# Reordering the second attention of a fused layer: last unit before the norm, key steps spread over units

## Chip, cores and metric

One core of one Trainium2 chip. The metric is the device time of one execution in microseconds (us); a comparison is a ratio of such times, measured in alternation on the same chip.

## The reference, cut to what matters

`x` is (4, 256, 128): 1024 tokens of 128 features, which lie as 8 tiles of 128 tokens by 128 features, two tiles to a batch entry. The result is `x + ffn(cond(x))`.

```
# cond: attention A (16 heads of 64, one shared key/value head, bias, mask, one null key), then layernorm
xn = layernorm(x, g_in); q = xn @ Wq; k, v = split(xn @ Wkv)
y  = layernorm(softmax(q k^T + bias) v @ Wo, g_out)
# ffn: attention B (8 query heads, 2 key/value heads of 128), then a mixture of 8 experts (2 used per token)
xn = rms(y, g1)
q, k, v = xn @ qgroup(w_q).T, xn @ qgroup(w_k).T, xn @ qgroup(w_v).T
k = rope(qgroup(k)); q = rope(q); v = qgroup(v)
h  = y + softmax(causal(q k^T / sqrt(128))) v @ qgroup(w_o).T
hn = rms(h, g2)
out = x + h + sum_e rw[:, e] * (silu(hn @ qgroup(w1[e]).T) * (hn @ qgroup(w3[e]).T)) @ qgroup(w2[e]).T
```

`qgroup` rounds groups of 128 numbers to 16 levels: maximum, minimum, scale, base, a product with the inverse scale, two rounding passes and a product with the scale. The weights are rounded on the chip, and so are the keys and values of attention B.

## The kernel before, in words

Every engine has its own program, written out by hand; semaphores (`ev("name")`) order the engines against each other, and within an engine the written order is the order of execution. A step that waits holds up all that stands behind it on its engine. SP and ACT also issue DMAs, each into a queue of its own.

**Start.** SP loads both halves of `x`, then `Wkv`, `Wq`, the mask and the weights of attention B, `Wo` last. ACT's queue loads `g_in`, the null key, two bias blocks and the small vectors (`nb_b`, `vn_b`, `vn_c` twice, `gout_b`). DVE takes the statistics of half 0 and half 1 of `x` (L816, L819), and only then normalises half 0 (L826); PE turns the tiles and multiplies.

**Attention A** (about 20 to 138 us): 8 pairs of heads, 4 units each.

**Attention B** (about 170 to 278 us): 16 units `n` = 0 to 15. A unit is two heads, two batch entries and one of the two token tiles of an entry: even `n` has the later tile (256 keys), odd `n` the earlier one (128 keys). What each engine does in turn `n`, in this order:

- PE: `turn_b(n-3)` (transposes of probabilities, L1530), first query product of head `n+4` (L1500, L1501), `scores_b(n)` (L1515, L1517), second query product, `mix_b(n-3)` (L1549), then in turns 3, 7, 11 `turn_keys` (L1484). From turn 12 on there are no query products, and `o_tile` (L1555) takes their place. The two query products share one PSUM bank with each other and with the turned keys, so that each waits for DVE or ACT to empty it.
- DVE: `turned_copy_b(n-3)` (L1077; only units with bank 5), `rope_q` (`qa`, L1051), `rowmax_b(n)` (L1063), `rope_q` (`qb`), `invert_b(n-1)`, and then what the table `between` has for the turn.
- ACT: `turned_copy_b(n-3)` (bank 4), `mix_copy_b(n-4)` (L699), `exps_b(n-1)` (L683), with `scale_kv` (L646), `dequantise_kv` (L654) and `copy_keys` (L659) in some turns.
- POOL: `normalise_b(n-1)` (L409), `rope_sum` (L404), and in turns 2, 6, 10 `key_products` (L434, L437) and `key_sum` (L446).

The keys and values lie in four blocks (two heads by two halves of the tokens). Block (0, 0) is made before turn 0. Each other block passes through `kv_max`, `kv_min` with seven small steps for the levels (L906 to L913), `scale_kv` on ACT, `kv_low`, `kv_ints` on DVE, `dequantise_kv` on ACT, `key_products` and `key_sum` on POOL, `turn_keys` on PE and `copy_keys` on ACT. The turned keys must be there before the next query product (turns 4 and 8) or score (turn 12).

From turn 10 DVE also rounds the first experts' weights: `max13(0)`, `min13(0)` with `levels_c`, `low13(0)` in turn 12 (it waits for POOL's `scale13(0)`), `ints13(0)` in turn 13 (SP waits for it before the next expert load), `max2(0)` in turn 14, `min2(0)` in turn 15.

**Tail of B.** PE: `turn_b(13)`, `mix_b(13)`, `turn_b(14)`, `mix_b(14)`, turn of the gate weights, `turn_x("rms2", 0, 0)` (L1469), `turn_b(15)`, `mix_b(15)`, then a wait for all 16 mix copies, `turn13` (L1629), a wait for the turned norm rows (`hn_ready`), `logits` (L1651), four `o_tile`. On ACT the square sums of the first half (L612) come ahead of `mix_copy_b(13)` and `turned_copy_b(14)`, and `transposed_copy` ahead of `mix_copy_b(15)`. On DVE `normalise_rms("rms2", 0)` (L985) comes ahead of `turned_copy_b(15)`.

**Experts** (278 us to the end): 56 units of `hidden` and `down`. In the first few, the second half of the norm is made: square sums (ACT), root (POOL), then on POOL one sum `hx = y + x` over all 1024 columns (L487), `scale2(1)`, `scale13(1)`; on DVE `normalise_rms("rms2", 1)`, `levels_c(1)`.

## Time and profile before

| | |
|---|---|
| median of 3 executions | 415.72 us (414.42 to 418.10) |
| profiled execution, whole time | 415.52 us |
| its span, first to last instruction | 413.8 us |
| outside the span | 1.72 us |
| PE busy | 354.8 us (86%) |
| DVE busy | 308.7 us (75%) |
| ACT busy | 238.8 us (58%) |
| POOL busy | 159.1 us (38%) |
| mean granted TensorE clock | 0.984 of 2.4 GHz |

The span is that of the profiled execution, one of many. Busy times are sums over stages that have different limits: attention A, attention B and the experts are to be read apart.

### The profile page before, as it was taken

What the parts mean: (1) busy time and instruction counts of PE and PEld (TensorE: products, weight loads), DVE (VectorE), ACT (ScalarE), POOL (GpSimd) and SP (SyncE); (2) the same over time, 40 slices, a digit from 0 to 9 for tenths busy, and PEclk for the clock granted to TensorE, in tenths of its full rate; (3) what the DMA queues carried; (4) which work ended last, traced back from release to release, by engine and by line L of the source; (5) the groups of instructions that cost most, each with busy time, mean ns of one, the idle gap of its engine ahead of it and who ended that gap; (6) DMA issues with size and microseconds to landing.
All of it is one profiled execution on the core that took longest, in us unless ns stands there. A gap on an engine that the chain in (4) does not pass through costs nothing.

```text
span 413.8 us, 7595 instructions
## 1 busy us (share of the span) xinstructions
PE 354.8 (86%) x2626; PEld 282.5 (68%) x2626; DVE 308.7 (75%) x824; ACT 238.8 (58%) x744; POOL 159.1 (38%) x139
## 2 busy tenths in 40 slices
PE   1979898989999887577989887979799899999996
PEld 0556565656668865356767776859687687888885
DVE  3598999976762469685776775678889989895654
ACT  1369797979984436456756633556456346446331
POOL 5035464546553143568573783250620220300000
PEclk9999999999999999898989998999999999999999
DMA  6601011011100110000000012003102100000000
GB/s 205 184 28 39 14 33 34 15 40 27 40 14 2 57 33 1 2 0 0 2 0 1 2 44 77 13 19 118 44 11 80 44 2 2 0 2 3 0 26 27
DMA packets 19577, 13.28 MB, mean 32 GB/s; under 512 B 2250, under 2 KB 18644, under 8 KB 19540
## 3 DMA queue, kind: packets, MB, share of 16 engines
q1 hardware_dynamic: 14308, 9.52, 7.7%
q10 hardware_dynamic: 5232, 3.29, 2.8%
q8 instruction: 21, 0.34, 0.3%
q14 instruction: 16, 0.13, 0.1%
HBM read 12.27 MB, written 0.52 MB: 31 GB/s over the span
## 4 chain that ended last, share of the span: by engine, by line
PE 44%; DVE 21%; POOL 14%; issue 11%; ACT 7%; DMA 1%; DVEq 0%; SPq 0%; ACTq 0%; POOLq 0%
PE ps L1698 4%; DVE px L869 4%; PE ps L1690 4%; POOL qrT L404 3%; PE ps L1353 3%; PE ps L1371 3%; PE ps L1665 3%; POOL px L409 3%; PE ps L1555 3%; PE ps L1669 3%; PE ps L1335 2%; PE ps L1666 2%; PE ps L1670 2%; POOL px L378 2%; PE ps L1317 2%
## 5 line engine op out<-in xcount | busy, mean ns | idle before, releaser
L378 POOL TENSOR_TENSOR px<-px,rec 128x1024 f32<-128x1024 f32 (+1 forms) x32 | 47.0, 1470 | 63.8 <-DVE rec L882 63.8
L762 ACT ACTIVATE oT<-ps,weight_stat 128x512 f32<-128x512 f32 x56 | 38.3, 686 | 49.4 <-PE ps L1666 49.2
L520 ACT ACTIVATE px<-px,negm 128x129 f32<-128x129 f32 (+1 forms) x128 | 56.6, 448 | 10.0 <-DVE negm L877 10.0
L1240 DVE SCALAR_TENSOR_TENSOR oT<-ps,weight_stat,oT 128x512 f32<-128x512 f32 x56 | 41.7, 748 | 20.8 <-ACT oT L762 17.2
L869 DVE CUSTOM_DVE_ANT_0 px<-ps,bias 128x128 f32<-128x128 f32 (+1 forms) x128 | 37.9, 351 | 4.4 <-PE ps L1335 3.7
L409 POOL TENSOR_TENSOR px<-px,rec 128x1024 f32<-128x1024 f32 (+1 forms) x16 | 25.2, 1576 | 36.7 <-DVE rec L1069 36.6
L1371 PE MATMUL ps<-pt,v_sb 128*64 128x128 f32 x384 | 28.0, 280 | 8.7 <-DVE pt L890 5.8
L1371 PEld LDWEIGHTS ps<-pt,v_sb 128*64 128x64 f32 x384 | 20.6, 136 | 20.4 <-DVE pt L890 11.5
L1549 PE MATMUL ps<-pt,kv_sb 128*128 128x256 f32 x96 | 28.4, 440 | 5.3 <-DVE pt L1077 3.2
L890 DVE COPY pt<-ps 128x512 f32<-128x512 f32 x32 | 21.8, 680 | 14.6 <-PE ps L1353 14.6
L1353 PE MATMUL ps<-identf,px 128*128 128x128 f32 x192 | 27.5, 279 | 5.1 <-POOL px L378 5.1
L1353 PEld LDWEIGHTS ps<-identf,px 128*128 128x128 f32 x192 | 21.1, 141 | 13.8 <-issue 9.1
L1515 PE MATMUL ps<-kT,qrT 128*128 128x128 f32 (+1 forms) x128 | 29.9, 356 | 0.3 <-ACT kT L659 0.3
L1549 PEld LDWEIGHTS ps<-pt,kv_sb 128*128 128x128 f32 x96 | 20.8, 222 | 10.4 <-issue 3.0
L683 ACT ACTIVATE px<-ps,negm 128x256 f32<-128x256 f32 (+1 forms) x64 | 26.2, 443 | 2.4 <-DVE negm L1063 2.4
L1335 PE MATMUL ps<-kT,qT 64*128 64x256 f32 (+1 forms) x256 | 26.1, 324 | 0.0
L404 POOL TENSOR_TENSOR qrT<-qa,qb 128x512 f32<-128x512 f32 x16 | 20.3, 1272 | 10.9 <-DVE kv_sb L1038 5.2
L520 ACT ACTIVATION_READ_ACCUMULATOR px<-px,negm 128x1 f32 x128 | 24.4, 191 | 0.0
L1515 PEld LDWEIGHTS ps<-kT,qrT 128*128 128x128 f32 x128 | 20.6, 195 | 5.5 <-issue 1.0
L1063 DVE TENSOR_REDUCE negm<-ps 128x4 f32<-128x1024 f32 (+1 forms) x16 | 15.2, 953 | 10.7 <-PE ps L1517 10.7
L1335 PEld LDWEIGHTS ps<-kT,qT 64*128 64x128 f32 x256 | 20.9, 189 | 1.3
L692 ACT ACTIVATE pt<-ps 128x512 f32<-128x512 f32 x12 | 7.1, 595 | 24.1 <-PE ps L1530 24.1
(238 smaller groups left out, 936.1 us busy)
## 6 DMA issues: line engine op xcount, KB each, us to landing
wraw<-in_L_ffn_w SPq DMA_DIRECT2D x12, 192.0 KB, 2.6
bias<-in_fside_16xSxS ACTq DMA_DIRECT2D x8, 256.0 KB, 2.7
bias<-in_fside_16xSxS ACTq DMA_DIRECT2D x8, 128.0 KB, 2.2
k_rot<-in_L_ffn_w SPq DMA_DIRECT2D x2, 448.0 KB, 3.2
kv_sb<-in_L_ffn_w SPq DMA_DIRECT2D x2, 448.0 KB, 3.5
kv_sb<-in_L_ffn_w SPq DMA_DIRECT2D x4, 192.0 KB, 3.1
x_sb<-in_x SPq DMA_DIRECT2D x2, 256.0 KB, 4.6
wq_full<-in_L_cond_Wq SPq DMA_DIRECT2D x1, 512.0 KB, 7.0
```

The lines of the kernel that those rows point to most:

```text
L378: pool.tensor_tensor(px[u][:, :, 0:W], px[u][:, :, 0:W], rec[u][:].unsqueeze(2).to_broadcast([P, 4, W]), ALU.mult).then_inc(s_norm, 1)
L404: pool.tensor_tensor(qrT[p % 3][:, hd, :], qa[f % 2][:], qb[f % 2][:], ALU.add).then_inc(ev("q_summed"), 1)
L409: pool.tensor_tensor(px[u][:, :, 0:W], px[u][:, :, 0:W], rec[u][:].unsqueeze(2).to_broadcast([P, 4, W]), ALU.mult).then_inc(ev("normalised ...
L520: ins = act.activation(px[u][:, k, 0:W + 1], px[u][:, k, 0:W + 1], ACT.Exp, bias=negm[u][:, k:k + 1], scale=-1.0, accum_out=sums[u][:, k:k ...
L762: act.activation(gate[n % NBUF], ps[:, 2 * (n % 2), :], ACT.Silu, scale=st[n // (2 * FG) % 2][:, 2, s:s + 1]).then_inc(ev("gate_ready"), 1)
L869: ins = dve.tensor_tensor_reduce(px[u][:, n, 0:W], ps[:, 2 * k + hd, b2 * W:(b2 + 1) * W], bias_sb[i][:, hd, :], -1.0, -MASKED, ALU.add, A ...
L1240: dve.scalar_tensor_tensor(out=up[n % NBUF], in0=ps[:, 2 * (n % 2) + 1, :], scalar=st[n // (2 * FG) % 2][:, 2, FG + s:FG + s + 1], in1=gat ...
L1335: ins = pe.matmul(ps[:, 2 * k + hd, b2 * W:(b2 + 1) * W], qT[r, t * P:(t + 1) * P], keys[r, b * N:b * N + W], start=False, stop=(b2 == 1), ...
L1353: ins = pe.transpose(ps[:, bank, (n % 4) * P:(n % 4 + 1) * P], px[u][:, hd * 2 + b2, jt * P:(jt + 1) * P], identf[:])
L1371: ins = pe.matmul(ps[hd * DH:(hd + 1) * DH, 6, at * P:(at + 1) * P], v_sb[:, t, :], pt[u % 2][:, blk(i, hd, b2, jt), :], start=(jt == 0), ...
L1515: pe.matmul(ps[:, bank, c0:c0 + W], qrT[n // 2 % 3][:, hd, t * P:(t + 1) * P], kT[:, kv, b * N:b * N + W], start=True, stop=False)
L1549: ins = pe.matmul(mixed[:, :, b2, :], kv_sb[:, t, KVH + kv, :], probs[:, :, b2, jt, :], start=(jt == 0), stop=(jt == i))
```

## The change

It has five parts.

1. Loads at the start: the second half of `x` goes from second place in SP's queue to first place in ACT's. `nb_b` and `vn_b` go ahead of the bias blocks on ACT's queue. `vn_c` (twice) and `gout_b` go to the end of SP's loads with a semaphore of their own, `late_small_in`. DVE waits for two small loads instead of five before the null scores; ACT waits for the late ones before its first exponentials, DVE before the gain of the first layernorm.
2. Key steps of B: on DVE each of `kv_ints(1,0)`, `kv_max(0,1)`, `kv_min(0,1)`, `kv_max(1,1)` and `kv_min(1,1)` goes one turn later, and `kv_low` with `kv_ints` go together into turns 5 and 9. On ACT `scale_kv` goes from turns 3 and 7, ahead of the exponentials, to turns 4 and 8, behind them; `dequantise_kv` goes one turn later.
3. First experts' weights on DVE: `max2(0)` goes from turn 14 to turn 12, `low13(0)` from 12 to 13, `ints13(0)` from 13 to 14.
4. Tail of B: PE turns and mixes unit 15 before it turns the norm rows; DVE copies unit 15 before it normalises the rows; ACT takes the squares behind `turned_copy_b(14)`, and copies the mix of unit 15 before it copies the turned rows.
5. POOL: `hx = y + x` is split into two halves, both ahead of the root of the second half's squares.

```
@@ sync
-            sp.dma_start(x_sb[:, T // 2:T, :], tiles_of_x[:, T // 2:T, :]).then_inc(ev("second_half_of_x"), 16)
             sp.dma_start(wkv_sb[:], Wkv).then_inc(s_wkv, 16)
...
             sp.dma_start(wo_sb[:], Wo.rearrange("(c p) d -> p c d", p=P)).then_inc(s_wo, 16)
+            for dst, src in ((vn_c[0:DH, :], cond[1].rearrange("(d o) -> d o", o=1)),
+                             (vn_c[DH:P, :], cond[1].rearrange("(d o) -> d o", o=1)),
+                             (gout_b[:], g_out.partition_broadcast(P))):
+                sp.dma_start(dst, src).then_inc(ev("late_small_in"), 16)
@@ gpsimd
+            def residual(half):
+                hs = slice(half * 4, half * 4 + 4)
+                pool.wait_ge(ev("rms2_y"), half + 1)
+                pool.tensor_tensor(hx[:, hs, :], y_sb[:, hs, :], x_sb[:, hs, :], ALU.add).then_inc(ev("hx_ready"), 1)
             split("hn_ready", 0, "hn_split")
+            residual(0)
+            residual(1)
             root_of_squares("rms2", 1)
-            pool.tensor_tensor(hx, y_sb[:], x_sb[:], ALU.add).then_inc(ev("hx_ready"), 1)
             scale2(1)
@@ scalar
+            act.dma_start(x_sb[:, T // 2:T, :], x.rearrange("b (i p) d -> p (b i) d", p=P)[:, T // 2:T, :]).then_inc(ev("second_half_of_x"), 16)
...
+            for dst, src in ((nb_b[:], null_bias.partition_broadcast(P)),
+                             (vn_b[:], cond[1].partition_broadcast(P))):
+                act.dma_start(dst, src).then_inc(s_small, 16)
             for i in (1, 0):
...
-            for dst, src in ((nb_b[:], null_bias.partition_broadcast(P)),
-                             (vn_b[:], cond[1].partition_broadcast(P)),
-                             (vn_c[0:DH, :], cond[1].rearrange("(d o) -> d o", o=1)),
-                             (vn_c[DH:P, :], cond[1].rearrange("(d o) -> d o", o=1)),
-                             (gout_b[:], g_out.partition_broadcast(P))):
-                act.dma_start(dst, src).then_inc(s_small, 16)
...
+            act.wait_ge(ev("late_small_in"), 48)
             pair(0)
@@ scalar, loop over units of B
-                if n in (3, 7):
-                    scale_kv(n // 7, 1)
                 if n:
                     exps_b(n - 1)
-                if n in (1, 5, 9):
-                    dequantise_kv(*{1: (1, 0), 5: (0, 1), 9: (1, 1)}[n])
+                if n in (4, 8):
+                    scale_kv(n // 8, 1)
+                if n in (2, 6, 10):
+                    dequantise_kv(*{2: (1, 0), 6: (0, 1), 10: (1, 1)}[n])
...
-            square_sums("rms2", 0)
             mix_copy_b(last - 2)
             turned_copy_b(last - 1)
+            square_sums("rms2", 0)
             mix_copy_b(last - 1)
...
+            mix_copy_b(last)
             act.wait_ge(ev("rms2_turned"), 1)
             transposed_copy(0, 0, g2_c, "hn_ready")
-            mix_copy_b(last)
@@ vector
-            between = {0: [(kv_low, 1, 0), (kv_ints, 1, 0)], 1: [(kv_max, 0, 1)], 2: [(kv_min, 0, 1)], 3: [(kv_low, 0, 1)], 4: [(kv_ints, 0, 1)],
-                       5: [(kv_max, 1, 1)], 6: [(kv_min, 1, 1)], 7: [(kv_low, 1, 1)], 8: [(kv_ints, 1, 1)]}
+            between = {0: [(kv_low, 1, 0)], 1: [(kv_ints, 1, 0)], 2: [(kv_max, 0, 1)], 3: [(kv_min, 0, 1)], 5: [(kv_low, 0, 1), (kv_ints, 0, 1)],
+                       6: [(kv_max, 1, 1)], 7: [(kv_min, 1, 1)], 9: [(kv_low, 1, 1), (kv_ints, 1, 1)]}
...
                 if n == 12:
+                    max2(0)
+                if n == 13:
                     low13(0)
-                if n == 13:
+                if n == 14:
                     ints13(0)
-                if n == 14:
-                    max2(0)
...
             turned_copy_b(last - 1)
+            turned_copy_b(last)
             normalise_rms("rms2", 0)
-            turned_copy_b(last)
             low2(0)
@@ tensor
             pe.wait_ge(ev("exp_b"), UNITS_B)
-            turn_x("rms2", 0, 0)
             turn_b(last)
             mix_b(last)
+            turn_x("rms2", 0, 0)
             pe.wait_ge(ev("mix_copied_b"), 4 * PAIRS_B)
```

## Rows read from the trace of the kernel before

**Rows 1.** Windows: us, busy per engine (count), granted TensorE clock, DMA share, GB/s.
```profile
219.00:241.00 22.00, 19.43 (x116) 15.78 (x114) 17.23 (x23) 12.64 (x52) 12.89 (x11) 1.00 0.01 1
...
190.00:192.00 2.00, 2.00 (x6) 1.56 (x5) 1.25 (x3) 1.46 (x8) 1.89 (x3) 0.50 0.00 0
```

**Rows 2.** Timeline of the start: start, duration, instruction, idle time before it and releaser.
```profile
4.33 0.87 DVE L816 BATCH_NORM_STATS2 stats<-x_sb 128x6 f32<-128x128 f32 x4 [4.33 <-DMA x_sb<-in_x]
...
7.02 0.87 DVE L816 BATCH_NORM_STATS2 stats<-x_sb 128x6 f32<-128x128 f32 x4 [1.53 <-DMA x_sb<-in_x]
...
8.26 1.11 DVE L826 TENSOR_SCALAR xh<-x_sb,mv,rstd 128x128 f32<-128x128 f32 x4
...
12.23 0.38 SPq L295 DMA_DIRECT2D wo_sb<-in_L_cond_Wo  x1
...
21.97 0.51 ACT L520 ACTIVATE px<-px,negm 128x257 f32<-128x257 f32 x1 [3.93 <-DVE negm L877]
```

**Rows 3.** DMA issues: tile, queue, count, size, us from issue to landing.
```profile
wo_sb<-in_L_cond_Wo SPq DMA_DIRECT2D x1, 512.0 KB, 6.6
...
k_rot<-in_L_ffn_w SPq DMA_DIRECT2D x1, 448.0 KB, 3.1
```

**Rows 4.** Timeline of attention B, turns 1 to 3, single engines.
```profile
178.98 0.50 PE L1500 MATMUL ps<-x_hi,wqrT 128*128 128x512 f32 x1 [1.04 <-DVE qa L1051]
...
185.33 1.20 DVE L1009 TENSOR_REDUCE ps<-kv_sb 128x8 f32<-128x1024 f32 x1
...
189.31 0.53 PE L1500 MATMUL ps<-x_hi,wqrT 128*128 128x512 f32 x1 [1.91 <-DVE qa L1051]
...
190.07 3.37 PE L1549 MATMUL ps<-pt,kv_sb 128*128 128x256 f32 x8
...
190.46 1.27 POOL L446 TENSOR_TENSOR k_rot<-k_rot,wq_full 128x512 f32<-128x512 f32 x1
...
193.27 0.60 PE L1484 MATMUL ps<-identf,k_rot 128*128 128x128 f32 x4
```

**Rows 5.** Timeline of PE in turns 5, 7 and 11 of attention B.
```profile
201.90 0.50 PE L1500 MATMUL ps<-x_hi,wqrT 128*128 128x512 f32 x1 [0.43 <-DVE qa L1051]
...
213.29 0.61 PE L1500 MATMUL ps<-x_hi,wqrT 128*128 128x512 f32 x1 [1.90 <-DVE qa L1051]
...
236.57 0.50 PE L1500 MATMUL ps<-x_hi,wqrT 128*128 128x512 f32 x1 [1.23 <-DVE qa L1051]
```

**Rows 6.** Timeline around turn 13 of attention B: SP, DVE and PE.
```profile
240.47 0.35 SPq L271 DMA_DIRECT2D k_rot<-in_L_ffn_w  x1
...
247.19 2.85 DVE L1119 SCALAR_TENSOR_TENSOR wraw<-wraw,weight_stat 128x1792 f32<-128x1792 f32 x1 [2.09 <-POOL wraw L415]
...
250.86 3.54 PE L1549 MATMUL ps<-pt,kv_sb 128*128 128x256 f32 x8 [2.43 <-DVE pt L1077]
```

**Rows 7.** Timeline of the tail of attention B: PE and DVE.
```profile
271.94 1.99 PE L1549 MATMUL ps<-pt,kv_sb 128*128 128x256 f32 x8 [1.20 <-ACT pt L692]
...
272.35 2.29 DVE L985 TENSOR_SCALAR xh<-y_sb,rstd 128x128 f32<-128x128 f32 x4 [0.88 <-POOL rstd L350]
...
278.13 0.96 PE L1629 MATMUL ps<-identb,i 128*128 128x128 bf16 x14 [0.75 <-ACT oT L699]
278.92 1.01 PE L1651 MATMUL ps<-wgT,xnT 128*128 128x8 f32 x8
```

**Rows 8.** Timeline of DVE at 147 us, then POOL, DVE and PE at 292 us.
```profile
147.22 0.87 DVE L985 TENSOR_SCALAR xh<-y_sb,rstd 128x128 f32<-128x128 f32 x4 [2.79 <-POOL rstd L350]
...
292.32 2.36 POOL L487 TENSOR_TENSOR wq_full<-y_sb,x_sb 128x1024 f32<-128x1024 f32 x1
...
292.45 2.90 DVE L985 TENSOR_SCALAR xh<-y_sb,rstd 128x128 f32<-128x128 f32 x4
...
294.90 0.83 PE L1469 MATMUL ps<-identf,xh 128*128 128x128 f32 x4 [0.99 <-DVE xh L985]
...
297.53 0.50 PE L1669 MATMUL ps<-x_hi,w13T_even 128*128 128x512 f32 x1 [1.33 <-DVE oT L1240]
```

More of the change, by code:

```diff
@@ L841, in _ @@
             dve.wait_ge(s_pe0, 11)
-            dve.wait_ge(s_small, 16 * 5)
+            dve.wait_ge(s_small, 16 * 2)
             m0(dve.scalar_tensor_tensor(out=snull[:], in0=ps[:, 6, 0:T * HA].rearrange("p (t h) -> p t h", h=HA),
@@ L1027, in normalise_output @@
                 link(ins)
+                dve.wait_ge(ev("late_small_in"), 48)
                 dve.tensor_tensor(y_sb[:, hs, :], xh[:, hs, :], gout_b[:].unsqueeze(1).to_broadcast([P, 4, D]),
@@ L1247, in add_expert @@
                 if q == 0 and e == 0:
-                    dve.wait_ge(ev("hx_ready"), 1)
+                    dve.wait_ge(ev("hx_ready"), 2)
                 if e:
```

## The prediction, made before the result was known

> **What bounds the kernel now.** I read the windows by stage first, to find where PE is slow, then the timelines of attention B engine by engine, and last the chain of waits at both ends of that stage. PE is the busiest engine, and outside attention B it is nearly always busy. In attention B it is not. Two things are to be seen there. First, PE stands idle, each time behind DVE: 1.91 us in turn 3 [rows 4], 1.90 us in turn 7 [rows 5], 2.43 us in turn 13 [rows 6]. Second, each of these three is followed by a stretch at half clock: the window 190 to 192 us has a granted clock of 0.50, PE busy all through it [rows 1], and eight mixing matmuls take 3.37 us there and 3.54 us in turn 13 [rows 4, 6], where the same eight take 1.99 us elsewhere [rows 7]. An idle time of 1.23 us in turn 11 [rows 5] lies in a stretch whose clock stayed at 1.00 [rows 1]. So a stall of about 2 us on DVE costs PE about 3.5 us. What DVE did in each: in turns 3 and 7 it came late out of a key minimum and its level steps, begun at 185.33 us in turn 2 [rows 4]; in turn 13 it sat 2.09 us waiting for POOL and then 2.85 us in `low13(0)`, while the copy of unit 10 that PE needed stood behind it [rows 6].
>
> **The change part by part.** All terms are in the times of the profiled execution, 415.52 us as a whole.
>
> Start. DVE takes the statistics of half 0 at 4.33 us, waits 1.53 us, and takes those of half 1 at 7.02 us; it normalises nothing before 8.26 us [rows 2], and all that follows hangs on that. With the second half first in ACT's queue, both halves share the bandwidth from the start. At best half 0 still lands at 4.33 us and half 1 in its shadow. DVE then needs 0.87 us for half 0 and about 0.4 us to combine it (7.02 + 0.87 to 8.26, rounded up), so that half 1 starts at 5.6 us: a gain of 1.4 us. If half 0 is held up by its neighbour to 5 us, the gain is 0.7; if half 1 comes as late as now, 0. I take 0.8, range 0 to 1.4.
>
> The Trainium skill ("DMA: Bandwidth & Descriptors", section Issuing engines are not separate DMA queues) says that DMAs from SP and ACT end on the same 16 engines, and that issuing from several saves only the sequencer's issue time. No run here shows it yet; by it this term would be about half, and the sum 0.3 us smaller.
>
> The late small loads now stand behind `Wo`, which was issued at 12.23 us and took 6.6 us [rows 2, 3], so they land from about 18.8 us on, 20 at the latest if three short transfers add a microsecond. ACT waits for them ahead of its first exponentials, at 21.97 us [rows 2] less the gain, say 21. That costs nothing; the cover is the 1 to 2 us between, and beyond it each microsecond late costs one. DVE's own wait for them, ahead of the first layernorm's gain, comes after attention A.
>
> Turn 1. `kv_ints(1,0)` leaves the place ahead of `qa`, on which PE waited 1.04 us [rows 4]. It now follows `invert_b(0)` while PE does scores, so PE and, through the scores, POOL's key sum in turn 2 come 1.0 us earlier.
>
> Turn 3. The minimum with its levels goes behind the work PE waits for. The mix then starts some 1.9 us earlier and at full clock (1.4 us less). That would bring `turn_keys` 3.3 us forward, but the key sum on POOL ends at 190.46 + 1.27 = 191.73 us, and `turn_keys` now starts at 193.27 us [rows 4]. So POOL becomes the releaser and 1.5 us is the gain, with an idle time of about 1.5 us left in front of `turn_keys`.
>
> Turn 7. The same stall, 1.90 us and a cold mix [rows 5], the same key sum behind it: 1.5 us.
>
> Turns 5 and 9. DVE leaves out a pass (`kv_ints` of turns 4 and 8) ahead of the copy and `qa` for which PE waited 0.43 us [rows 5], once in each: 0.9 us for the two.
>
> What takes up the moved steps: the minimum runs in turns 3 and 7 while PE waits for the keys; `scale_kv` in turns 4 and 8 runs while ACT waits for the next transposes; `kv_low` and `kv_ints` together take 2.4 us (two passes like the minimum's 1.20 [rows 4]) in turns 5 and 9 and push `qa` to a few tenths of a microsecond before PE needs it. That last cover is thin; without it 0.3 us goes in each. `dequantise_kv` comes a turn later, but POOL needs it only after the next normalising and rope sum, about 4 us later. Sum of the units: 1.0 + 1.5 + 1.5 + 0.9 = 4.9 us, range 1.5 (two cold stretches and the thin cover gone) to 5.5 (turn 2 gains from turn 1 as well).
>
> Turns 12 to 15. `max2(0)` takes the place of `low13(0)`. Its load is issued at 240.47 us [rows 6] and takes 3.1 us [rows 3], so it is there at 243.6 us; DVE comes to it at about 245. It is one pass of about 1.1 us, and waits for nobody, so the copy of unit 10 is ready before PE has ended the scores. The idle 2.43 us goes, and with it the half clock, 3.54 - 1.99 = 1.55 us [rows 6, 7]: 4.0 us. `low13(0)` in turn 13 stands behind that copy, and PE asks for DVE's next copy some 4 us later, after a mix and an `o_tile`; 2 to 2.9 us fit in. `ints13(0)` ends nearly 5 us later, and SP's next expert load with it, which DVE first reads behind the logits, at 278.92 us now [rows 7]. Range 2.4 (the idle time alone) to 4.2.
>
> Tail. PE waits 1.20 us for ACT's copy of unit 14 [rows 7], because the square sums (about 1.2 us) and a mix copy are ahead of it; without the squares 0.65 goes. The turn of the norm rows leaves the place ahead of unit 15, another 1.0: the mix copies, for which `turn13` waits at 278.13 us, are ready 1.7 us earlier. But the norm rows come only 1.2 us earlier: the squares are taken later, the normalising now stands behind DVE's copy of unit 15, and its four steps, 2.29 us beside POOL's `scale2(0)` [rows 7] and 0.87 us alone [rows 8], still meet that product. The logits at 278.92 us [rows 7] need these rows. So the next wait is the norm, and I take 1.2, range 0 to 1.7.
>
> The halves of `hx`. POOL's sum of 2.36 us lies beside the second normalising on DVE, which takes 2.90 us there [rows 8] and 0.87 us without such a neighbour. Moved ahead of the root, the halves run while ACT takes the squares; `residual(1)` adds a wait for the second half's output sum, and behind it on POOL stand the root, `scale2(1)` and `scale13(1)`; it must end before ACT's squares do, with about 1 us to spare. DVE gains 2.0 us. PE waits 0.99 us for the rows and 1.33 us for the next product of gate and up [rows 8], 2.3 in all: I take 1.9, range 1.0 to 2.3. `residual(0)` may delay the routing steps by up to its own 1.2 us, and DVE has half a microsecond of slack there; that is in the range.
>
> Sum: 0.8 + 4.9 + 4.0 + 1.2 + 1.9 = 12.8 us. 415.52 - 12.8 = 402.7 us. The profiled execution is 0.2 us below the median, so that is the forecast for the median too.
>
> **The rivals.**
>
> The clock falls again. In turns 3 and 7 PE still waits about 1.5 us for the keys. Idle times of 1.23 us left the clock alone, 1.90 us lowered it [rows 1, 5]; 1.5 lies between. Price 1.4 us each: 404.1 with one, 405.5 with both. For it: nearer to neither. Against: turn 11, which has no key minimum ahead of it, already goes as turns 3 and 7 would.
>
> The keys are the bound. If the key chain on POOL starts as late as now, because the units' pace doesn't improve in turn 1, the units give nothing, and 4.9 us stay: 407.6. For it: POOL's chain is what is late next. Against: in turn 3 the keys lay ready 1.5 us before PE turned them.
>
> Turn 12 still stalls. The change would not do there what it says if `max2(0)` waits for its load as `low13(0)` waited for POOL. From 3.5 us of delay on, nothing is gained there: 406.7. Against: the load's row.
>
> Slower. ACT's new wait. All exponentials of attention A stand behind three transfers at the end of SP's queue. The price is one to one beyond about 21 us; it decides only if they land after 34 us, and makes the kernel slower by over 1% from 38 us on: 420 us or more. Against: the transfer ahead of them landed at 18.8.
>
> **How the numbers follow.** Forecast 402.7: 0.55. Clock falls: 0.25. Keys are the bound: 0.10. Turn 12 stalls: 0.07. Slower: 0.03. The range takes the rivals but the last, with the bounds of the terms: all at their best give 1.4 + 5.5 + 4.2 + 1.7 + 2.3 = 15.1, so 400.4; the forecast's terms with the units and the start at nothing give 408.4. I say 400.4 to 408.4. The runs shown spread over 0.9%, so 1% (411.4) is what can be told from no change; every case but the last lies below that. Faster 0.95, same 0.03, slower 0.02.
>
> **What would show it.** DVE's second statistics at 5 to 6 us instead of 7. In turns 3 and 7 no idle time on PE of more than 0.5 us behind `qa`, the eight mixing matmuls at about 2 us, and an idle time of about 1.5 us in front of `turn_keys`, released by POOL's key sum. In turn 13 no idle time in front of the mix. In the tail, the logits waiting for ACT's copies of the norm rows. The second normalising at about 0.9 us. It is wrong if PE's idle times reappear behind `kv_low` and `kv_ints` in turns 6 and 10, if the granted clock still dips, or if what attention B gains is lost in the experts, whose matmuls and loads I take to shift as a block.

## The result: 401.1 us, and the profile after

| | before | after |
|---|---|---|
| median (range) | 416.39 us (414.42 to 418.10), 4 executions | 401.10 us (400.81 to 403.56), 4 executions |
| ratio, 95% interval | | 0.9647 (0.9588 to 0.9706) |
| profiled execution, its span | 415.52, 413.8 us | 400.81, 399.1 us |
| mean granted clock of TensorE | 0.984 | 0.995 |

The profiled executions differ by 14.71 us, where 12.8 was forecast; the median lies inside the range given. To see which term made the difference, the span is cut at instructions that both traces have. Each line is the time between two of them, as the difference of two start times in the PE timeline:

| stretch, and the prediction's terms in it | before | after | gain | forecast |
|---|---|---|---|---|
| start of the span to the first score of attention B (start) | 170.68 | 168.11 | 2.57 | 0.8 |
| to the first `turn_keys` of the units, turn 3 (turns 1 and 3) | 22.59 | 19.86 | 2.73 | 2.5 |
| to `turn_keys` of turn 7 (turn 5 and turn 7) | 23.98 | 21.95 | 2.03 | 1.95 |
| to `turn_keys` of turn 11 (turn 9) | 22.56 | 21.94 | 0.62 | 0.45 |
| to the first `o_tile`, turn 12 | 4.52 | 4.51 | 0.01 | 0 |
| to the logits (turns 12 to 15 and tail) | 34.59 | 29.71 | 4.88 | 5.2 |
| to the second `turn13` (halves of `hx`) | 29.85 | 28.01 | 1.84 | 1.9 |
| to the end of the span | 105.03 | 105.01 | 0.02 | 0 |

Seven of eight stretches came within 0.35 us of the forecast. The start gave three times its term.

**Start, after.** The timeline of DVE, then of ACT, in the changed kernel (start, duration, instruction, idle time before it and its releaser):

```profile
4.00 0.87 DVE L825 BATCH_NORM_STATS2 stats<-x_sb 128x6 f32<-128x128 f32 x4 [4.00 <-DMA x_sb<-in_x]
...
5.06 0.84 DVE L825 BATCH_NORM_STATS2 stats<-x_sb 128x6 f32<-128x128 f32 x4
...
6.71 1.12 DVE L835 TENSOR_SCALAR xh<-x_sb,mv,rstd 128x128 f32<-128x128 f32 x4 [0.35 <-POOL rstd L353]
8.05 1.12 DVE L835 TENSOR_SCALAR xh<-x_sb,mv,rstd 128x128 f32<-128x128 f32 x4 [0.22 <-POOL rstd L353]
...
19.57 0.51 ACT L528 ACTIVATE px<-px,negm 128x257 f32<-128x257 f32 x1 [4.26 <-DMA gout_b<-in_L_cond_g_out]
```

Against [rows 2]: the second statistics wait for nothing, 1.96 us earlier than before, and the first half isn't held up by its neighbour. The second normalising takes 1.12 us. And the first exponentials wait for `gout_b`, which the prediction had counted as covered.

**Units, after.** The timeline of PE in turns 3 and 7, with POOL's two ends of the key chain:

```profile
183.92 0.51 PE L1510 MATMUL ps<-x_hi,wqrT 128*128 128x512 f32 x1 [0.45 <-DVE qa L1061]
...
184.49 1.89 PE L1559 MATMUL ps<-pt,kv_sb 128*128 128x256 f32 x8
187.97 0.63 PE L1494 MATMUL ps<-identf,k_rot 128*128 128x128 f32 x4 [1.59 <-POOL k_rot L449]
...
183.81 1.28 POOL L437 TENSOR_TENSOR k_rot<-kv_sb,cs_tok 128x512 f32<-128x512 f32 x1
...
186.56 1.26 POOL L449 TENSOR_TENSOR k_rot<-k_rot,wq_full 128x512 f32<-128x512 f32 x1
...
205.88 0.50 PE L1510 MATMUL ps<-x_hi,wqrT 128*128 128x512 f32 x1 [0.32 <-DVE qa L1061]
...
209.92 0.63 PE L1494 MATMUL ps<-identf,k_rot 128*128 128x128 f32 x4 [1.58 <-POOL k_rot L449]
```

These answer to [rows 4, 5]. The waits for `qa` of 1.91 and 1.90 us are 0.45 and 0.32, the eight mixing matmuls take 1.89 us instead of 3.37, and PE waits 1.59 us in front of `turn_keys`, for POOL's key sum: the new wait that was forecast, at its size.

**Turns 12 to 15, tail and `hx`, after.** DVE and PE in turn 13, then PE, DVE and POOL in the tail and in the first expert units:

```profile
242.32 2.00 DVE L1129 SCALAR_TENSOR_TENSOR wraw<-wraw,weight_stat 128x1792 f32<-128x1792 f32 x1
...
240.52 1.97 PE L1559 MATMUL ps<-pt,kv_sb 128*128 128x256 f32 x8
...
259.56 1.97 PE L1559 MATMUL ps<-pt,kv_sb 128*128 128x256 f32 x8 [0.83 <-DVE pt L1087]
...
262.91 1.38 DVE L994 TENSOR_SCALAR xh<-y_sb,rstd 128x128 f32<-128x128 f32 x4
...
264.93 0.95 PE L1639 MATMUL ps<-identb,i 128*128 128x128 bf16 x14 [0.25 <-ACT oT L708]
266.08 1.06 PE L1661 MATMUL ps<-wgT,xnT 128*128 128x8 f32 x8 [0.20 <-ACT x_hi L629]
...
276.54 1.28 POOL L492 TENSOR_TENSOR wq_full<-y_sb,x_sb 128x512 f32<-128x512 f32 x1 [7.77 <-DVE y_sb L1169]
...
279.79 0.88 DVE L994 TENSOR_SCALAR xh<-y_sb,rstd 128x128 f32<-128x128 f32 x4
...
282.86 0.50 PE L1679 MATMUL ps<-x_hi,w13T_even 128*128 128x512 f32 x1 [0.83 <-DVE oT L1250]
```

The mix of unit 10 has neither an idle time ahead of it (2.43 us in [rows 6]) nor a cold clock, and `low13(0)`, a turn later, waits for nobody. The logits wait 0.20 us for ACT's copies of the norm rows, as forecast for the tail ([rows 7] is before). The second normalising takes 0.88 us instead of 2.90 [rows 8], since POOL's half sum is over at 277.82.

### The profile page after: what moved, and what is told of

It is laid out like the page before. It is cut to its first block, busy times and chain, and to the rows that moved or that the text cites. A ratio compares the mean times of both kernels' runs of the same rounds, so it can differ in the third digit from the quotient of the medians.

```text
span 399.1 us, 7598 instructions
## 1 busy us (share of the span) xinstructions
PE 348.9 (87%) x2626; PEld 278.8 (70%) x2626; DVE 304.1 (76%) x824; ACT 238.5 (60%) x744; POOL 160.2 (40%) x140
## 4 chain that ended last, share of the span: by engine, by line
PE 30%; POOL 9%; DVE 8%; issue 7%; ACT 2%; DVEq 0%; POOLq 0%; ACTq 0%
PE ps L1708 4%; PE ps L1700 4%; POOL qrT L407 3%; POOL px L412 3%; PE ps L1675 3%; PE ps L1679 3%; PE ps L1559 3%; PE ps L1680 2%; PE ps L1676 2%; PE ps L1705 2%; PE ps L1525 2%; PE ps L1565 2%; DVE oT L1250 1%; POOL wq_full L440 1%; PE ps L1540 1%
## 5 line engine op out<-in xcount | busy, mean ns | idle before, releaser
L381 POOL TENSOR_TENSOR px<-px,rec 128x1024 f32<-128x1024 f32 (+1 forms) x32 | 47.0, 1468 | 57.3 <-DVE rec L891 57.3
L412 POOL TENSOR_TENSOR px<-px,rec 128x1024 f32<-128x1024 f32 (+1 forms) x16 | 26.9, 1680 | 25.8 <-DVE rec L1079 25.8
L1559 PE MATMUL ps<-pt,kv_sb 128*128 128x256 f32 x96 | 23.9, 384 | 2.5 <-DVE pt L1087 1.6
L1073 DVE TENSOR_REDUCE negm<-ps 128x4 f32<-128x1024 f32 (+1 forms) x16 | 15.3, 956 | 10.0 <-PE ps L1527 10.0
L1559 PEld LDWEIGHTS ps<-pt,kv_sb 128*128 128x128 f32 x96 | 17.6, 189 | 6.3 <-ACT pt L701 2.0
L1327 PE MATMUL ps<-xnT,wq_full 128*128 128x512 f32 x32 | 18.7, 667 | 0.0
```

Of the source, the lines that this page charges most:

```text
L381: pool.tensor_tensor(px[u][:, :, 0:W], px[u][:, :, 0:W], rec[u][:].unsqueeze(2).to_broadcast([P, 4, W]), ALU.mult).then_inc(s_norm, 1)
L412: pool.tensor_tensor(px[u][:, :, 0:W], px[u][:, :, 0:W], rec[u][:].unsqueeze(2).to_broadcast([P, 4, W]), ALU.mult).then_inc(ev("normalised ...
L1559: ins = pe.matmul(mixed[:, :, b2, :], kv_sb[:, t, KVH + kv, :], probs[:, :, b2, jt, :], start=(jt == 0), stop=(jt == i))
```

## Experiments

Each was timed against the kernel before on the same chip; the numbers of the kernel after are those above.

### Each part undone in the changed kernel

Five kernels, each the changed one with one part put back as in the kernel before: the start, the key steps, the order of `low13`, `ints13` and `max2`, the tail, the sum `hx`. The edits are the parts of the diff, backwards. The first and the fourth, for instance:

```
             sp.dma_start(x_sb[:, 0:T // 2, :], tiles_of_x[:, 0:T // 2, :]).then_inc(s_x, 16)
+            sp.dma_start(x_sb[:, T // 2:T, :], tiles_of_x[:, T // 2:T, :]).then_inc(ev("second_half_of_x"), 16)
...
-            act.wait_ge(ev("late_small_in"), 48)
...
```

```
...
+            turn_x("rms2", 0, 0)
             turn_b(last)
             mix_b(last)
-            turn_x("rms2", 0, 0)
```

> The changed kernel with its loads at the start as before; all else as changed. Theory (the parts add up): ACT's first exponentials come 2.4 us later, at about 22.0 us, everything behind them shifts as a block, and the time is about 2.5 us above the changed kernel's, 403.6 us. Rival (the first attention takes up a shift of its start): the exponentials are late by 2.4 us, but the first scores of attention B by under 1 us, and the time is within 1 us of 401.1 us.

> The changed kernel with the key steps of attention B on DVE and ACT as before; all else as changed. Theory: the idle times of 1.9 us on PE behind the key minimum come back in turns 3 and 7, with a granted clock of about 0.5 behind each and eight mixing matmuls in about 3.3 us; attention B is 5.4 us longer up to the scores of unit 12; time about 406.5 us. Rival (PE would wait for the keys anyway): the stalls are back, but the keys come no later than in the changed kernel, and it is under 2 us.

> The changed kernel with the first experts' weight steps in turns 12 to 14 as before. Theory: DVE waits for POOL in turn 12, the copy of unit 10 is late, PE idles about 2.4 us in turn 13 and its next mix runs at half clock in about 3.5 us; 4.0 us longer, about 405.1 us. Rival (the stall only moves the wait): what PE loses in turn 13 it gains at the end of attention B, where DVE's chain of levels sets the pace; under 2 us.

> The changed kernel with the tail of attention B (last unit, squares, norm rows) as before. Theory: 1 us longer (0.8 to 1.2), about 402.2 us; PE's wait in front of the mix of unit 14 is 1.2 us again, and the first experts' turn waits for the mix copies. Rival (the norm rows were the bound in either order): no difference beyond 0.3 us.

> The changed kernel with one whole sum of y and x on POOL behind the root, as before. Theory: DVE's second normalising takes 2.9 us instead of 0.88 beside it, PE waits 1 us for the rows and 1.3 us for the next product; 1.9 us longer, about 403.0 us. Rival (DVE has slack there): the steps take 2.9 us but the experts' products are not late; under 0.5 us.

| undone | median (range) | ratio to before (95%) | what the part is worth: its ratio less 0.9647, of 416.4 us | forecast term |
|---|---|---|---|---|
| start | 404.59 (404.08 to 405.72) | 0.9724 (0.9697 to 0.9751) | 3.2 | 0.8 |
| key steps | 406.03 (405.79 to 407.44) | 0.9736 (0.9690 to 0.9782) | 3.7 | 4.9 |
| `low13`, `ints13`, `max2` | 407.74 (404.18 to 407.80) | 0.9758 (0.9699 to 0.9816) | 4.6 | 4.0 |
| tail | 403.11 (401.90 to 404.16) | 0.9667 (0.9619 to 0.9715) | 0.8 | 1.2 |
| `hx` | 406.35 (402.93 to 407.12) | 0.9718 (0.9649 to 0.9788) | 3.0 | 1.9 |

The five add up to 15.3 us, and the whole change gave 14.7 (3.53% of 416.4). But each number is uncertain by about 3 us either way: the agreement of the sums is no proof that no part's gain is absorbed by another, and the tail's 0.8 can't be told from nothing by these times.

The medians also mix executions with different clocks. The record has the mean granted clock of each. Of the changed kernel three executions took 400.8 to 401.2 us at 0.995 and one 403.56 us at 0.981; with `hx` whole again, one took 402.93 us at 0.996 and three 405.6 to 407.1 us at 0.977 to 0.983. The kernels with `low13` and with `hx` undone came out 2.6 and 3.4 us above what was expected (405.1 and 403.0 us); the one execution of each at the higher clock took 404.18 and 402.93. If only the executions with the highest clock of each kernel are compared with the three at 0.995, the parts are worth 3.3 (start), 5.0, 3.2, 1.0 and 1.95 us, 14.5 in all; for `low13` and `hx` that is a single execution each.

The stretches of the traces size the parts better. With the start undone, all stretches from the first `turn_keys` on are those of the changed kernel to 0.02 us: the first score of B comes 3.58 us later, and the span ends 4.1 us later. With the key steps undone, the three stretches from the first score to `turn_keys` of turn 11 take 70.01 us instead of 63.75, 6.3 more, where 5.4 was expected. With `low13` ahead again, the stretch from the first `o_tile` to the first `turn13` grows from 28.56 to 32.59 us, 4.03; its stall is back in PE's line of turn 13:

```profile
245.81 2.80 PE L1559 MATMUL ps<-pt,kv_sb 128*128 128x256 f32 x8 [2.44 <-DVE pt L1087]
```

With the tail undone, the stretch to the logits grows by 0.82. With `hx` whole again, `logits` to the second `turn13` takes 31.29 us, 3.28 more: 1.84 of it is what the stretch had before, and about 1.4 a lowered clock (the windows 286 to 290 and 290 to 294 us have 0.73 and 0.84).

With the start undone, the start came out slower than in the kernel before by 0.85 us (first exponentials at 22.82 us instead of 21.97). 0.73 of that is in four products on PE, which took 3.56 us there and 2.83 us in the kernel before. Their shortest, median and longest (ns), in the kernel before and in this one:

```profile
L1423 PE MATMUL ps<-xnT,wkk x4: 593/879/1061, 13.7 to 15.9; 128*128 128x512 f32 x4
L1430 PE MATMUL ps<-xnT,wkk x4: 1001/1061/1061, 13.8 to 16.3; 128*128 128x512 f32 x4
```

It goes with the clock. The traces' records of the granted clock begin, at 1.00, at 15.56 us before and at 17.14 us here; a window ahead of the first record reads 1.00 because nothing is recorded there. Products that end before the first record take 1.06 us and those behind it 0.59. In the changed kernel the record begins at 12.56 us, and the four take 2.56 us. A further 0.49 us is lost here in the stretch behind the first score of B, where the window 170 to 174 us has a clock of 0.50. So of the 4.1 us by which this span is longer than that of the changed kernel, 1.5 lie where the clock was lower for longer (1.00 in the four products and 0.49). Why the clock rose later than before, with PE's first product only 0.11 us later, is not shown.

### Where the start's gain comes from

Three kernels, all from the kernel before. The first has only the second half of `x` moved to the head of ACT's queue:

```
-            sp.dma_start(x_sb[:, T // 2:T, :], tiles_of_x[:, T // 2:T, :]).then_inc(ev("second_half_of_x"), 16)
...
+            act.dma_start(x_sb[:, T // 2:T, :], x.rearrange("b (i p) d -> p (b i) d", p=P)[:, T // 2:T, :]).then_inc(ev("second_half_of_x"), 16)
             act.dma_start(gin_c[:], g_in.rearrange("(d o) -> d o", o=1)).then_inc(ev("gain_in"), 16)
```

> The kernel before with one edit: the second half of x goes first in ACT's queue; the small loads stay on ACT's queue behind the bias blocks. Theory (own queue): the second half lands at about 4.5 us instead of 7.0, the normalising of half 0 starts at about 6.7 us instead of 8.3, and the first exponentials come at about 20 us; time about 414 us. Rival (only the issue time is saved): the second half lands 0.5 us earlier, and the start gains 0.5 us. Second question: if POOL's bias masks still run beside the normalising of half 1, its four steps take 1.8 us and 0.7 us of the start's 2.4 us are not gained; if they take 1.1 us, all of it is.

The second leaves the loads and moves POOL's masking of the bias behind the normalising of `x`:

```
+            pool.wait_ge(s_dve0, 26)
             mask_bias(0, 1)
             mask_bias(0, 0)
```

> The kernel before with one added wait: POOL puts the mask on the first two bias blocks only when DVE has normalised all of x; loads as before. Theory (POOL's mask beside DVE's normalising costs 0.7 us of the start): the four normalising steps of half 1 take 1.1 us instead of 1.83, and PE's first product and the first exponentials come about 0.7 us earlier. Rival (it was the late second half alone): the steps still take 1.8 us, or PE starts no earlier. The whole time moves by under 1 us, which the clock of one look cannot tell; the verdict is in the trace.

The third was made after the result of the first: it has its move, and besides takes `vn_c` and `gout_b` from ACT's queue to the end of SP's.

```
             sp.dma_start(wo_sb[:], Wo.rearrange("(c p) d -> p c d", p=P)).then_inc(s_wo, 16)
+            for dst, src in ((vn_c[0:DH, :], cond[1].rearrange("(d o) -> d o", o=1)),
+                             (vn_c[DH:P, :], cond[1].rearrange("(d o) -> d o", o=1)),
+                             (gout_b[:], g_out.partition_broadcast(P))):
+                sp.dma_start(dst, src).then_inc(ev("late_small_in"), 16)
...
-                             (vn_c[0:DH, :], cond[1].rearrange("(d o) -> d o", o=1)),
-                             (vn_c[DH:P, :], cond[1].rearrange("(d o) -> d o", o=1)),
-                             (gout_b[:], g_out.partition_broadcast(P))):
+            act.wait_ge(ev("late_small_in"), 48)
             pair(0)
...
```

> The kernel before with two of the start's edits: the second half of x first in ACT's queue, and vn_c and gout_b at the end of SP's queue (the bias stays ahead of nb_b and vn_b). Theory 1 (the gain of the earlier half was lost in the run of that edit alone because ACT was still issuing three small loads until 9.7 us): ACT's issues end at about 5.5 us, its first transposed copy runs at about 8.5, PE's first product at about 9.5, the first exponentials at 19.6 to 20.0 us instead of 21.97, and the time is 2.0 to 2.5 us below the kernel before, about 414.2. Rival (the order of nb_b, vn_b and the bias makes the gain, since it delays POOL's masks): the first exponentials at 20.3 us or later, the normalising of half 1 at 1.8 us beside the masks, and a gain of at most 1.6 us.

| kernel | median | ratio (95%) | second statistics | second normalising | first product on PE | first exponentials |
|---|---|---|---|---|---|---|
| before | 416.4 | | 7.02 | 9.79 + 1.83 | 11.95 | 21.97 |
| x_alone | 414.51 (413.39 to 417.05, 10 executions) | 0.9962 (0.9939 to 0.9985) | 5.13 | 8.11 + 1.11 | 11.89 | 22.09 |
| mask_late | 414.77 (1 execution) | none | 6.98 | 9.75 + 1.11 | 11.19 | 21.25 |
| x_small | 413.59 (412.73 to 414.21) | 0.9936 (0.9912 to 0.9960) | 5.05 | 8.03 + 1.47 | 9.82 | 18.99 |
| after | 401.10 | 0.9647 | 5.06 | 8.05 + 1.12 | 9.49 | 19.57 |

With the move alone, DVE has both halves normalised 2.4 us earlier (9.22 instead of 11.62), and PE's first product doesn't come earlier at all. The timeline of ACT and PE in that kernel shows what is late instead (ACTq are DMA issues):

```profile
4.03 1.25 ACTq L507 DMA_DIRECT2D vn_b<-in_cond  x1
5.31 2.26 ACTq L507 DMA_DIRECT2D vn_c<-in_cond  x2
7.61 2.12 ACTq L507 DMA_DIRECT2D gout_b<-in_L_cond_g_out  x1
9.76 1.28 ACT L509 ACT_TABLE_LOAD   x1 [9.76 <-issue]
...
11.16 1.25 ACT L513 ACTIVATE xnT<-ps,gin_c 128x512 f32<-128x512 f32 x2
...
7.26 2.49 PE L1310 MATMUL ps<-identf,xh 128*128 128x128 f32 x8 [7.26 <-DVE xh L826]
11.89 2.07 PE L1317 MATMUL ps<-xnT,wq_full 128*128 128x512 f32 x2 [2.13 <-ACT xnT L513]
```

PE had turned all eight tiles by 9.75 us, and ACT, which must copy them, was still issuing small loads until 9.73 and then loaded its table. Three issues took 4.4 us there. The third kernel takes these three off ACT (timeline of DVE and ACT):

```profile
8.03 1.47 DVE L828 TENSOR_SCALAR xh<-x_sb,mv,rstd 128x128 f32<-128x128 f32 x4 [0.23 <-POOL rstd L353]
...
5.32 1.28 ACT L510 ACT_TABLE_LOAD   x1 [5.32 <-issue]
...
18.99 0.51 ACT L521 ACTIVATE px<-px,negm 128x257 f32<-128x257 f32 x1 [4.00 <-DVE negm L879]
```

ACT's first copy runs at 8.44 us, PE's first product comes 2.07 us earlier than with the move alone, and the first exponentials 3.10 us earlier, 0.6 to 1.0 us before the time that was expected. Of that, 0.93 us are again the four products, 1.92 us instead of 2.85 (the clock record begins at 11.59 us and at 15.70). Its rival, that the order of the bias loads makes the gain, falls: here that order is as in the kernel before, and only 0.36 us of the masks' collision are left (1.47 us instead of 1.11). So in the profiled executions the move of the small loads, which the prediction costed only as a risk, is what turns the earlier landing into time.

The times don't bear that out for every execution. The move alone is 1.9 us faster in the median of ten executions, which reach from 413.39 to 417.05. Six of them, at a mean clock of 0.983, took 413.4 to 414.9 us; the kernel before took 415.2 to 415.4 at that clock, and the kernel with the small loads moved too 412.7 and 413.1. By these the move alone gives some 1.5 us and the small loads 0.9 more, so that the profiled execution, with 415.62 us at 0.984, seems to show a loss that most others didn't have. How ACT's issues lay in those is not recorded; that part of the cause stays open.

Of the 2.98 us at the first exponentials of the third kernel, 1.92 are left at the first score of attention B (168.76 us) and 1.3 at the end of its span (412.5 us). Most of the rest goes with the clock: PE waits 2.31 us there for POOL's first normalising at 24 us, as in every trace (at 24 to 28 us), and here the clock falls behind it. The window 26 to 30 us (us, PE busy, granted clock, DMA share, GB/s) in this kernel and in the changed one:

```profile
26.00:30.00 4.00, 4.00 (x29) 0.67 0.03 5
```

```profile
26.00:30.00 4.00, 3.50 (x36) 1.00 0.04 5
```

At the first score of B the clock is low for longer as well: 0.75 in the window 170 to 174 us of this kernel, 1.00 in that of the changed one.

The masks: with them out of the way the second normalising takes 1.11 us instead of 1.83, and PE's first product comes 0.76 us earlier. In the changed kernel the bias lands later (9.8 and 10.2 us from issue to landing, behind the half of `x`; before 6.1 and 7.4), and POOL's masks start at 13.25 us, long behind the normalising. The collision ends with the earlier half alone, too: in the kernel with nothing else moved the normalising ends at 9.22 us and the masks start at 9.50.

### The keys first on POOL

PE's new wait in turns 3, 7 and 11 was for POOL's key sum, and POOL came to the key products only after a normalising and a rope sum (181.58 to 183.85 us), though the dequantised block was ready at 179.0. This kernel is the changed one with the keys ahead of both in turns 2, 6 and 10. It was run a second time, five executions, beside one that also gives `gout_b` a semaphore of its own, so that ACT's first exponentials wait only for `vn_c`.

```
+                if n in (2, 6, 10):
+                    keys = {2: (1, 0), 6: (0, 1), 10: (1, 1)}[n]
+                    key_products(*keys)
+                    key_sum(*keys)
                 if n:
                     normalise_b(n - 1)
...
-                if n in (2, 6, 10):
-                    keys = {2: (1, 0), 6: (0, 1), 10: (1, 1)}[n]
-                    key_products(*keys)
-                    key_sum(*keys)
```

And what the kernel beside it has in addition (DVE waits for `gain_out_in` ahead of the first layernorm's gain):

```
...
+            sp.dma_start(gout_b[:], g_out.partition_broadcast(P)).then_inc(ev("gain_out_in"), 16)
...
...
-            act.wait_ge(ev("late_small_in"), 48)
+            act.wait_ge(ev("late_small_in"), 32)
...
```

> The changed kernel with one edit: in turns 2, 6 and 10 POOL makes the key products and the key sum ahead of the normalising and the rope sum. Theory (the keys are now what PE waits for): the idle times in front of the key turns, 1.59, 1.58 and 0.78 us, go, and the time falls by 3 to 4 us, to about 397.5 us. Rival (PE is bound by something that stands right behind the keys, as the probabilities that POOL now normalises later): the idle times move to another place and the time stays within 1 us of 401.1 us; or the rope sums come late and it gets slower.

> The changed kernel with POOL's key products and key sum ahead of its normalising in turns 2, 6 and 10, once more, beside the kernel that also splits the late loads' semaphore. Theory (what PE waited for in turns 3, 7 and 11 was the keys, and without these idle times the clock has no place to fall): 396 to 398 us, a ratio to the kernel before of 0.951 to 0.957, a spread of at most 1.5 us. Rival (the first run was favoured by its chip): 399 to 401 us.

> The changed kernel with POOL's key products and key sum ahead of its normalising in turns 2, 6 and 10, and with a semaphore of its own for gout_b, so that ACT waits only for vn_c ahead of its first exponentials. Theory (the last of the late small loads holds these exponentials by 0.3 us): they start at 19.2 to 19.3 us instead of 19.6 to 19.8, and the kernel ends 0.3 to 0.5 us below the one with the keys alone, in the same call. Rival (PE's backlog or the DMAs of vn_c set that time): no difference from the kernel with the keys alone.

| kernel | median (range) | ratio to before (95%) | first exponentials |
|---|---|---|---|
| keys_first | 397.15 (396.19 to 397.58) | 0.9539 (0.9518 to 0.9560) | 19.78 |
| keys_again | 397.05 (396.65 to 399.14) | 0.9550 (0.9522 to 0.9578) | 18.84 |
| both | 397.38 (396.24 to 398.07) | 0.9542 (0.9520 to 0.9564) | 18.98 |

The timeline of POOL and PE with the keys first:

```profile
180.38 1.27 POOL L437 TENSOR_TENSOR k_rot<-kv_sb,cs_tok 128x512 f32<-128x512 f32 x1
...
183.13 1.27 POOL L449 TENSOR_TENSOR k_rot<-k_rot,wq_full 128x512 f32<-128x512 f32 x1
...
185.02 1.89 PE L1559 MATMUL ps<-pt,kv_sb 128*128 128x256 f32 x8
186.75 0.60 PE L1494 MATMUL ps<-identf,k_rot 128*128 128x128 f32 x4
```

The wait of 1.59 us is gone, and nothing takes its place: from the first score of B to the first `o_tile` this kernel takes 63.98 us, the changed one 68.26. The idle times of the three turns were 1.59, 1.58 and 0.78 us, 3.95 in all. Both runs end 4 us below the changed kernel's median, so this is the version that beats both kernels. The second run reached from 396.65 to 399.14 us, a spread of 2.5 where at most 1.5 was expected: the mean clock was 0.983 in the slowest execution and 0.987 to 0.996 in the others, so the theory that the clock has no place left to fall is wrong.

The semaphore of its own gives nothing. With it, the first exponentials wait for `negm`; without it, in the second run, `gout_b` came last and they still started 0.14 us earlier, 0.10 us behind the end of `negm`. The first run waited for `negm`, until 19.78 us, and there too it was 0.10 us. So the loads land about when `negm` is ready, and which comes last changes from run to run; the theory of a steady 0.3 us falls.

## Why the prediction was right, and the term that was not

**What bounds the kernel.** Right: in attention B PE stood behind DVE, and in the kernel before each stall cost its length and a cold stretch. Taking the stalls out shortened just the stretches in which they lay.

**Start.** The mis-sized term: 0.8 with a bound of 1.4, measured 2.57. The step that failed was the bound. Half 1 was taken to land 1.4 us earlier at best, in the shadow of half 0's statistics, and everything behind it to shift by that. It did land in that shadow, but DVE's second statistics moved by 1.96 us: half 0 landed 0.33 us earlier than before (4.00 us, where the prediction kept 4.33), and the step from one half's statistics to the other's took 1.06 us, not 1.27. Of this 1.55 us reach the first normalising, which now waits 0.35 us for POOL's root. Three things add up to the 2.45 us by which the end of the second normalising moved (11.62 to 9.17): the first normalising starts 1.55 us earlier (8.26 to 6.71), the gap between the two is 0.19 shorter, and the second one takes 0.71 less because POOL's masks no longer lie beside it. The 1.83 us beside the 1.11 of the first half stood in the same timeline of the kernel before, one line further than [rows 2] go, and the prediction used the same effect for `hx`; it wasn't looked for here:

```profile
9.79 1.83 DVE L826 TENSOR_SCALAR xh<-x_sb,mv,rstd 128x128 f32<-128x128 f32 x4 [0.42 <-POOL rstd L350]
```

The other 1.55 us come from the transfers. The windows of the kernel before and of the one after, 2 to 5 us (us, DVE busy, granted clock, share of the 16 DMA engines, GB/s):

```profile
2.00:3.00 1.00, 0.00 (x0) 1.00 0.39 102
3.00:4.00 1.00, 0.00 (x0) 1.00 0.84 238
4.00:5.00 1.00, 0.67 (x4) 1.00 0.58 156
```

```profile
2.00:3.00 1.00, 0.00 (x0) 1.00 0.69 206
3.00:4.00 1.00, 0.00 (x1) 1.00 1.17 341
4.00:5.00 1.00, 1.00 (x8) 1.00 0.86 196
```

With the halves at the heads of two queues, more bytes move in each of these microseconds. The second half took 3.6 us from its issue at 0.80 us, so it was there at 4.4 us, before DVE had done with the first; before, DVE had it at 7.02.

On this the Trainium skill was weighed: "DMA: Bandwidth & Descriptors", section Issuing engines are not separate DMA queues, says that DMAs from several engines share the same 16 engines and that spreading them saves only the issue time. The traces here don't agree with the smaller term drawn from it. The issue moved by 0.48 us (1.28 to 0.80), the landing by 2.6 (7.02 to 4.4). Whether it is the second queue as such, or that nothing stands ahead of the half, no run here tells apart.

**The late small loads.** Costed at nothing, with a cover of 1 to 2 us. The landing was forecast well (20 at the latest; 19.5 us), but the exponentials were ready earlier than 21 because the start gained more, so the cover went, and they waited some 0.3 us for `gout_b` (19.57 us, with `negm` ready at 19.20). The rival's price, one to one, is not shown: taking `gout_b` out of that wait gave no time. What the term left out is the other side: off ACT's queue the loads free ACT: some 0.9 us by the times at equal clock, and the whole gain in the profiled execution of the kernel without that.

**Turns 1 to 9.** Right to 0.5 us in sum (5.38 measured, 4.9 forecast). With the key steps undone, the old waits return at their old size, 1.91 us in turns 3 and 7. The releaser that was named as next, POOL's key sum, is the one, and with it moved forward 4.0 us more were there. So the rival "the keys are the bound" was wrong only in its degree: they didn't take the gain, they capped it.

**Turns 12 to 15, and the tail.** 4.88 against 5.2. With `low13(0)` undone 4.03 us return, 2.44 of idle time among them; so its term of 4.0 was right, and the tail, 1.2, was worth 0.8 at the logits. `turn13` itself came 1.2 us earlier; the rest was lost at the norm rows, as was said. The first normalising took 1.38 us beside POOL, not 2.29.

**`hx`.** 1.84 against 1.9. The collision is gone, and `residual(1)`, though it waited 7.77 us for its input, held up nobody.

**The clock falls again.** The rival with a chance of 0.25 was rightly kept, and its price was about right. That it didn't come true in the profiled execution, nor by their mean clock in two others of the four, is in part luck: the prediction leaned on the 1.23 us of turn 11, and the length of an idle time turned out not to settle the clock. In the profiled execution of the changed kernel the idle times of 1.59 and 1.58 us left the clock at 1.00. In the execution with the tail undone, whose code is the same up to there, they did not both. PE's line in turn 7 and the windows around it (us, PE busy, granted clock, DMA share, GB/s):

```profile
210.99 0.63 PE L1494 MATMUL ps<-identf,k_rot 128*128 128x128 f32 x4 [1.57 <-POOL k_rot L449]
```

```profile
210.00:212.00 2.00, 1.01 (x8) 1.00 0.00 0
212.00:214.00 2.00, 1.66 (x5) 0.62 0.00 0
214.00:216.00 2.00, 2.00 (x7) 0.53 0.00 0
```

The stretch from there to `turn_keys` of turn 11 took 23.59 us instead of 21.94, 1.65 more, where 1.4 was the price. It is the same with `low13` or `hx` undone. The slowest of the four executions of the changed kernel, 2.75 us behind the fastest, had a mean clock of 0.981 and the others 0.995, so the spread goes with the clock; only the fastest has a profile, so where it fell is not shown. Without these idle times the mean clock was 0.996 and 0.987 in the profiled executions of the two runs with the keys first; the wait ahead of the first score (3.44 us) still lowers it in both, and in the second the wait at 24 us does too (0.67 from 26 to 30 us).

## What to carry to other kernels

When a load or a step moves ahead, ask what the engine that uses it next is doing at that moment: here a half of `x` that landed 2.6 us earlier moved nothing on PE in one profiled execution, until the engine that copies it had less to issue. Look at the mean clock of each execution before two medians are compared: at the highest clock three of the five parts came out closer to their terms than by the medians. Name the next releaser behind each stall that you remove and look whether it can be moved too; POOL's order of three steps was worth another 1% on top of a change that had just removed 3.5%. Look at neighbours on the engine beside: a normalising of 1.1 us that takes 1.8, or 0.9 that takes 2.9, is a collision, and it can end or begin when a transfer lands elsewhere.

## What the runs showed of the hardware

**The length of PE's idle time doesn't settle the clock.** Idle times of 1.23 [rows 5], 1.58 and 1.59 us left it at 1.00; one of 1.57 us was followed by 0.62 and 0.53; one of 1.91 us, with the key steps undone, left it at 1.00 in turn 3 (mix 1.89 us) and was followed by 0.82 and 0.50 in turn 7 (mix 2.99 us):

```profile
189.50 0.50 PE L1510 MATMUL ps<-x_hi,wqrT 128*128 128x512 f32 x1 [1.91 <-DVE qa L1061]
190.08 1.89 PE L1559 MATMUL ps<-pt,kv_sb 128*128 128x256 f32 x8
...
212.09 0.50 PE L1510 MATMUL ps<-x_hi,wqrT 128*128 128x512 f32 x1 [1.91 <-DVE qa L1061]
212.66 2.99 PE L1559 MATMUL ps<-pt,kv_sb 128*128 128x256 f32 x8
```

The wait of 2.31 us for POOL's first normalising left it at 1.00 before and after the change and was followed by 0.67 in the kernel with the half of `x` and the small loads moved. What else decides it, the rows don't show. The prediction read a border between 1.23 and 1.90 us out of three rows; there is none to be read.

**Issuing a small load is no fixed cost.** Issuing `gout_b` took ACT 0.60 us in the kernel before and 2.12 us with the half of `x` ahead of it in the same queue; in the changed kernel the two bias blocks took 2.42 us instead of 1.04. It isn't the order alone: the two loads of `vn_c` took 1.53, 2.01 and 2.35 us in three kernels with the same order on both queues (before, the masks late, the start undone).

**A later transfer need not cost.** The bias, now behind the half of `x` and two small loads, takes some 3 to 4 us longer to land (9.8 and 10.2 us from issue, 6.1 and 7.4 before), and POOL's masks miss DVE's normalising by 4 us (9.17 to 13.25 us). What the later bias itself gave is small: with the bias in its old place behind an earlier half of `x`, the normalising took 1.11 us in one kernel and 1.47 in another, against 1.12.
